# A two-layer graph convolution: other order for the last groups of each layer, a buffer of its own for the last pair, earlier loads for the next layer

**Profile.** How to read it: one execution, slowest core, us unless ns; L and a number is a source line. 1 busy time by engine, 2 the same in 40 slices (tenths; PEclk the granted TensorE clock), 3 DMA queues, 4 the chain that set the end, 5 groups by cost and what they waited for, 6 DMA issues and landing times.

```text
span 2159.9 us, 31683 instructions
## 1 busy us (share of the span) xinstructions
PE 1594.8 (74%) x7595; PEld 1335.0 (62%) x7595; DVE 1603.0 (74%) x2041; ACT 1429.3 (66%) x1702; POOL 1589.4 (74%) x1628
## 2 busy tenths in 40 slices
PE   5777777777787878888857776766766676776675
PEld 4666666666676766666646665655655555665565
DVE  5777787777777877787757777777777776777676
ACT  2667676767667767676736666766666666666666
POOL 3777777777777777777737777777777777777775
PEclk8888888878778778787768878888888888788887
DMA  7776666666666676666546666666666666666663
GB/s 224 195 172 163 172 162 172 166 164 162 170 162 171 161 173 160 172 159 173 152 116 156 163 155 166 161 159 160 159 162 158 157 161 154 166 158 161 154 166 100
DMA packets 155563, 350.92 MB, mean 162 GB/s; under 512 B 54032, under 2 KB 86160, under 8 KB 155408
## 3 DMA queue, kind: packets, MB, share of 16 engines
q0 software_dynamic: 77376, 211.39, 38.0%
q1 hardware_dynamic: 77744, 138.95, 26.9%
q10 hardware_dynamic: 416, 0.27, 0.0%
HBM read 332.77 MB, written 17.69 MB: 162 GB/s over the span
## 4 chain that ended last, share of the span: by engine, by line
POOL 29%; issue 20%; PE 19%; DMA 13%; DVE 9%; ACT 7%; SPq 2%; DVEq 1%; POOLq 0%; ACTq 0%
POOL gathered L574 29%; PE ps L1200 12%; DMA gathered<-source_table,src_i 8%; DVE work L867 5%; DMA src_i<-src_cols 4%; ACT ps L658 3%; PE ps L1221 3%; DVE message L887 3%; ACT ps L648 2%; PE ps L1248 1%; ACT ps L660 1%; PE ps L1251 1%; PE ps L1164 1%; DMA target_table<-work 0%; SPq L394 0%
## 5 line engine op out<-in xcount | busy, mean ns | idle before, releaser
L574 POOL DMA_INDIRECT gathered<-source_table,src_i x1612 | 1579.8, 980 | 551.6 <-issue 504.4
L1200 PE MATMUL ps<-right,left 128*128 128x256 f32 x3224 | 1056.4, 485 | 444.6 <-DVE message L887 423.0
L1200 PEld LDWEIGHTS ps<-right,left 128*128 128x128 f32 x3224 | 739.6, 240 | 621.9 <-DVE message L887 271.1
L658 ACT ACTIVATE ps<-work 128x1024 f32<-128x1024 f32 x404 | 414.4, 1026 | 676.0 <-DVE work L867 676.0
L867 DVE TENSOR_TENSOR work<-ps,gathered 128x1024 f32<-128x1024 f32 x404 | 490.3, 1214 | 150.3 <-DMA gathered<-source_table,src_i 103.3
L1221 PEld LDWEIGHTS ps<-onehot,message 128*128 128x128 f32 x3224 | 495.6, 222 | 35.0 <-DVE message L887 4.8
L876 DVE SCALAR_TENSOR_TENSOR work<-work,ps 128x1024 f32<-128x1024 f32 x404 | 488.4, 1209 | 29.1 <-issue 28.7
L1221 PE MATMUL ps<-onehot,message 128*128 128x64 f32 x3224 | 473.9, 297 | 4.2 <-DVE message L887 4.2
L660 ACT ACTIVATE ps<-ps 128x1024 f32<-128x1024 f32 x404 | 406.4, 1006 | 12.9
L664 ACT ACTIVATE ps<-ps 128x1024 f32<-128x1024 f32 x404 | 400.3, 991 | 0.1
L887 DVE TENSOR_TENSOR message<-ps,work 128x512 f32<-128x512 f32 x404 | 276.1, 684 | 136.5 <-ACT ps L648 136.2
(11 more groups left out here) (78 smaller groups left out, 271.8 us busy)
## 6 DMA issues: line engine op xcount, KB each, us to landing
dst_b<-dst_row SPq DMA_DIRECT2D x136, 384.0 KB
left<-edge_feats SPq DMA_DIRECT2D x136, 384.0 KB, 4.6
gathered<-source_table,src_i POOLq DMA_INDIRECT x1612
right<-target_table SPq DMA_DIRECT2D x136, 64.0 KB, 4.9
source_table<-pair_tables SPq DMA_DIRECT2D x33, 128.0 KB
target_table<-pair_tables SPq DMA_DIRECT2D x33, 128.0 KB
source_table<-gathered SPq DMA_DIRECT2D x5, 640.0 KB, 3.4
target_table<-work SPq DMA_DIRECT2D x5, 640.0 KB, 8.2
```

Source lines behind the costliest of these rows:

```text
L574: pool.indirect_dma_start(out=gathered[:, slot, k * C:(k + 1) * C], out_offset=None, in_=source_table[layer][0:nodes, :], in_offset=bass.I ...
L658: nc.scalar.activation(half, z[:, h, 0:width], ACT.Abs).then_inc(act_step, 1)
L1200: last = nc.tensor.matmul(ps[:, Z_AT[h] + k * C:Z_AT[h] + (k + 1) * C], left[:, q, e:e + P], right[:, layer, q, :], start=True, stop=True)
```

**Starting point.**

| what | value |
|---|---|
| median of 3 runs | 2161.98 us (2160.51 to 2165.83) |
| the profiled execution | 2161.7 us, span 2159.9 us |
| POOL (GpSimd) busy | 1589.4 us, 74%, nearly all in 1612 gathers of 980 ns (L574) |
| VectorE, TensorE, ScalarE busy | 1603.0, 1594.8, 1429.3 us |
| chain that ended last | POOL 29%, issue 20%, PE 19%, DMA 13%, DVE 9%, ACT 7% |
| between the layers, 1080 to 1100 us: POOL, PE, DVE, ACT busy | 0.00, 14.07, 13.53, 7.64 us |
| 1100 to 1120 us: the same | 10.38, 8.39, 6.33, 3.88 us |

**Reference program.**

```python
h = jnp.maximum(_layernorm(x, axis=-1), 0.0)              # 3125 nodes, 128 features
def _cgconv(x, src, dst, edge_attr, Wf, bf, Ws, bs, gamma, beta, rmean, rvar):
    z = jnp.concatenate([x[dst], x[src], edge_attr], axis=-1)      # 103125 edges, sorted by dst
    msg = jax.nn.sigmoid(z @ Wf + bf) * jax.nn.softplus(z @ Ws + bs)
    summed = jax.ops.segment_sum(msg, dst, num_segments=n)
    cnt = jax.ops.segment_sum(jnp.ones((dst.shape[0],), x.dtype), dst, num_segments=n)
    out = summed / jnp.maximum(cnt, 1.0)[:, None]
    out = (out - rmean) * jax.lax.rsqrt(rvar + BN_EPS) * gamma + beta
    return out + x
return x + layer2(layer1(h))                              # the same edges in both layers
```

**Change tried.** The last group's single quad is taken out of VectorE's common loop and put into another order with the quad before it. TensorE counts both last groups early (one into a bank of its own), makes the source part of the pair before the last ahead of the last quads' sums, and the two target parts after both source parts. The last pair's nodes go into `late_h`. SyncE issues the next layer's loads before the last four table stores, which now go source, source, target, target, their addresses read beforehand. ScalarE's order follows.

```diff
+        late_h = sb("late_h", [P, SPAN])
+        LATE_COUNT_AT = PART_AT[0]
...
                 if layer:
-                    sp.wait_ge(spread_ready, layer * GROUPS)
-                    sp.wait_ge(z_ready, layer * QL)
-                    for q in range(2):
+                    for g in range(2):
+                        sp.wait_ge(spread_ready, layer * GROUPS - 1 + g)
+                        load_targets(g, g)
+                    for g in range(2):
                         for h in range(QUADS):
-                            sp.wait_ge(rows_landed[3 * q + h], rows_value(layer - 1, q, h, slot_uses(q, h) - 1))
+                            sp.wait_ge(rows_landed[3 * g + h], rows_value(layer - 1, g, h, slot_uses(g, h) - 1))
+                        load_sources(layer, g, g, 0)
+                        sp.wait_ge(z_ready, layer * QL - 1 + g)
+                        load_feats(g, g)
+                    return
...
+            def store_late_output():
+                first = first_of(PAIRS - 1)
+                sp.wait_ge(pair_updated, 2 * PAIRS)
+                sp.wait_ge(pair_out_stored, (PAIRS - 1) * 16)
+                sp.dma_start(out[:, bass.ds(first, SPAN)], late_h[:, :]).then_inc(pair_out_stored, 16)
+
+            def store_late_tables():
+                firsts = [first_of(PAIRS - 2), first_of(PAIRS - 1)]
+                for t in range(2):
+                    stored = (sources_stored, targets_stored)[t]
+                    table = (source_table, target_table)[t][1]
+                    for k, tables in enumerate((pair_tables, late_tables)):
+                        sp.wait_ge(pair_taken, 2 * (PAIRS - 2) + (1 + k + 2 * t))
+                        sp.wait_ge(stored, (PAIRS - 2 + k) * 16)
+                        sp.dma_start(table[bass.ds(firsts[k], SPAN), :], tables[:, t, :]).then_inc(stored, 16)
...
-                        if not (known and g == 0 and h == 0):
+                        if not (known and g == 0 and h == 0) and not last:
                             gate(n - 1, (h - 1) % RING, QUAD)
...
                 def finish():
+                    gate((layer + 1) * QL - 2, RING - 1, QUAD)
                     gate((layer + 1) * QL - 1, 0, LAST_TILES)
                     if layer == 0:
                         for t in range(2):
-                            take_part(PAIRS - 2, t, LATE_AT[0][t], pair_tables)
-                        for t in range(2):
-                            take_part(PAIRS - 1, t, LATE_AT[1][t], late_tables)
+                            take_late(0, t, pair_tables)
+                            take_late(1, t, late_tables)
...
                 def finish():
...
+                    edge_onehot(LAST_GROUP, 1, LAST_TILES)
+                    update_pair(PAIRS - 2, bass.ds(before, SPAN))
+                    softplus(end - 2, RING - 1, QUAD)
+                    if layer == 0:
+                        add_counts(1, win, GROUPS, GROUPS - 2, LATE_COUNT_AT)
+                        add_counts(1, last, GROUPS, GROUPS - 1)
                     softplus(end - 1, 0, LAST_TILES)
+                    product(end - 2, RING - 1, QUAD, end - 4)
                     if layer == 0:
-                        add_counts(1, last, GROUPS, GROUPS - 2)
-                    add_sums(LAST_GROUP - 1, 0, win, end - 1)
-                    if layer == 0:
-                        add_counts(0, win, GROUPS - 1, GROUPS - 1)
-                        add_residual(PAIRS - 2, bass.ds(before, SPAN))
+                        bound_counts(PAIRS - 1, wide, GROUPS)
                     product(end - 1, 0, LAST_TILES, end - 3)
                     if layer == 0:
-                        bound_counts(PAIRS - 1, wide, GROUPS)
+                        add_residual(PAIRS - 2, bass.ds(before, SPAN))
                         invert_counts(PAIRS - 1, wide)
+                    add_sums(LAST_GROUP - 1, 0, win, end - 1)
                     add_sums(LAST_GROUP, 1, last, end)
                     mean_of_pair(PAIRS - 1, wide, GROUPS)
-                    update_pair(PAIRS - 1, wide)
+                    update_pair(PAIRS - 1, wide, late_h)
...
                 def finish():
                     g = LAST_GROUP
                     if layer == 0:
-                        count(g, 1, 2 * (PAIRS - 3) + 1, LAST_TILES)
+                        pe.wait_ge(onehot_ready, GROUPS)
+                        pe.wait_ge(sums_added, GROUPS - 2)
+                        count(g - 1, 0, 2 * (PAIRS - 3) + 1, GROUP, LATE_COUNT_AT)
+                        count(g, 1, None, LAST_TILES)
                     pe.wait_ge(messages_ready, QBASE + QL - 2)
                     add_up(g - 1, 0, 1)
+                    if layer == 0:
+                        make_part(PAIRS - 2, 0, LATE_AT[0][0])
                     pe.wait_ge(messages_ready, QBASE + QL - 1)
                     add_up(g - 1, 0, 2)
                     if layer == 0:
-                        for t in range(2):
-                            make_part(PAIRS - 2, t, LATE_AT[0][t])
-                        pe.wait_ge(counts_added, GROUPS - 1)
+                        pe.wait_ge(counts_added, GROUPS)
                     pe.wait_ge(messages_ready, QBASE + QL)
                     add_up(g, 1, 0)
                     if layer == 0:
-                        for t in range(2):
-                            make_part(PAIRS - 1, t, LATE_AT[1][t])
+                        make_part(PAIRS - 1, 0, LATE_AT[1][0], late_h)
+                        make_part(PAIRS - 2, 1, LATE_AT[0][1])
+                        make_part(PAIRS - 1, 1, LATE_AT[1][1], late_h)
```

More of the change, by code:

```diff
@@ L476, in step @@
                         load_targets(g + 3, 1 - q)
-                    if layer == 0 and q == 1 and not (known and g < 3):
+                    if layer == 0 and q == 1 and not (known and (g < 3 or g == LAST_GROUP)):
                         store_part(i - 1, 0, pair_tables)
@@ L490, in finish @@
                     if layer == 0:
-                        store_part(PAIRS - 2, 1, pair_tables)
-                        for t in range(2):
-                            store_part(PAIRS - 1, t, late_tables)
+                        store_late_tables()
                     else:
-                        store_output(PAIRS - 1)
+                        store_late_output()
                 return step, finish
@@ L652, in step @@
                     known = isinstance(g, int)
+                    last = known and g == LAST_GROUP
                     for h in range(quads_of(g)):
@@ L671, in finish, with take_late @@
                         for t in range(2):
-                            take_part(PAIRS - 2, t, LATE_AT[0][t], pair_tables)
-                        for t in range(2):
-                            take_part(PAIRS - 1, t, LATE_AT[1][t], late_tables)
+                            take_late(0, t, pair_tables)
+                            take_late(1, t, late_tables)
                 return step, finish
+            def take_late(k, t, tables):
+                act.wait_ge(pair_made, 2 * (PAIRS - 2) + (1 + k + 2 * t))
+                if k == 0:
+                    act.wait_ge((sources_stored, targets_stored)[t], 16 * (PAIRS - 2))
+                at = LATE_AT[k][t]
+                nc.scalar.activation(tables[:, t, :], ps[:, at:at + C], ACT.Copy).then_inc(pair_taken, 1)
             def take_part(pair, t, at, tables):
@@ L920, in add_sums, with add_counts @@
                         .then_inc(sums_added, 1)
-                def add_counts(q, win, counted, added):
+                def add_counts(q, win, counted, added, counts_at=None):
                     dve.wait_ge(group_counted, counted)
@@ L926, in add_counts @@
                         dve.wait_ge(counts_added, added)
-                    at = COUNT_AT[q]
+                    at = COUNT_AT[q] if counts_at is None else counts_at
                     nc.vector.tensor_tensor(counts[:, win], counts[:, win], ps[:, at:at + WINDOW], ALU.add)\
@@ L954, in mean_of_pair, with update_pair @@
                         .then_inc(pair_mean, 1)
-                def update_pair(pair, win):
+                def update_pair(pair, win, updated=pair_h):
                     dve.wait_ge(pair_mean, pair + (PBASE + 1))
@@ L962, in update_pair @@
                     elif layer == 0:
-                        dve.wait_ge(pair_made, 2 * pair)
+                        if updated is pair_h:
+                            dve.wait_ge(pair_made, 2 * pair)
                         dve.wait_ge(residual_added, pair)
@@ L967, in update_pair, with add_residual @@
                         dve.wait_ge(residual_added, PAIRS)
-                    else:
+                    elif updated is pair_h:
                         dve.wait_ge(pair_out_stored, 16 * pair)
                     nc.vector.scalar_tensor_tensor(
-                        out=pair_h[:, :], in0=mean[:, :], scalar=shift[:, layer:layer + 1],
+                        out=updated[:, :], in0=mean[:, :], scalar=shift[:, layer:layer + 1],
```

(41 more changed lines are left out.)

**Outcome.** Run time stayed within half a per cent, down by 0.42%.

| | before | after |
|---|---|---|
| median of 8 runs each, us | 2162.44 (2158.78 to 2165.83) | 2153.03 (2149.53 to 2155.34) |
| the profiled execution's span, us | 2159.9 | 2153.5 |
| GpSimd's stand between the layers, us | 28.43 | 23.26 |

The ratio is 0.9958, 95% interval 0.9946 to 0.9971: 0.42% faster, 9.4 us of the medians; the interval's ends are 6.3 and 11.7 us. A second set of runs of the changed kernel gave the same (2152.61 against 2162.84 us, 0.9959, 0.9943 to 0.9974).

A forecast was written before the change was run, and what follows sets the result against it. The prediction took the chain from the last messages to the last source store's landing as the bound: 2.1, 1.1 and 3.2 us saved (6.4), 0.3 given back, 0.6 at the end, so 6.7 off 2161.98: 2155.3 us, range 2151.5 to 2159.0.

The forecast's parts named there:

- The stretch between the layers is bound by the chain to the last source store's landing: Between the layers, GpSimd stands 28.43 us until the last source rows reach DRAM; each us removed starts layer 2 one earlier.
- The store lands 3.2 us sooner without loads in flight: Last source store between the layers: landing falls from 5.62 us with 1.5 MB of loads to 2.4 us, saving 3.2 us.
- The store goes out 1.1 us sooner because SyncE is free: Last source store's issue after its copy: 0.3 us in place of 1.4, loads gone ahead and addresses read, saving 1.1 us.
- TensorE reaches the last source part 2.1 us sooner, as the target part goes behind it: End of layer 1: the target part of the pair before the last moves behind the last source part, saving 2.1 us.
- The target tables come last, so 0.3 us is given back at the first products: Start of layer 2: first products come later with the target tables, giving back perhaps 0.3 us.
- At the end the address read early gives 0.6 us, the reordered quads nothing: End of layer 2: early reading of the output's address saves 0.6 us; reordered quads gain nothing, the last full quad's gate being later.
- The early loads may run into the last gathers: End of layer 1: early loads delay VectorE's last quads, costing some 9 us, near 2165 us; chance of slower 0.03.

**Why the prediction was right in direction and near in size.**

The forecast was 2155.3 us, 6.7 us off; the time was 2153.03 us, 9.4 us off (6.3 to 11.7 by the interval). The main cause of the gain is that GpSimd, whose gathers pace the layers, starts layer 2 earlier, because the store it waits for is issued sooner and lands sooner: its first gather came 20.85 us after VectorE's last addition of layer 1 before the change and 13.60 us after it with the change, 7.25 us. From there to the last addition of layer 2 it is 1040 us, before and after, and GpSimd stands no longer than 0.3 us between two gathers. That the time follows the first gather was shown: with the loads moved right ahead of the last source store, that gather came 7.6 us later and the kernel took 2160.28 us against 2152.61, 7.7 us more (6.5 by the ratios to the kernel before), and the intervals do not meet.

- **The stretch between the layers is bound by the chain to the last source store's landing.** It held, as above.
- **The store lands 3.2 us sooner without loads in flight.** It held: issue to first gather fell from 6.48 to 3.28 us, and the landing from 5.62 to 2.43 us. With only the loads put back behind the first of the four table stores, the same store landed in 5.77 us; with only the loads taken ahead in the old kernel it landed in 1.70 us and the kernel gained 5.2 us by the ratio (0.9976, 0.9965 to 0.9987). The Trainium skill, "DMA: Bandwidth & Descriptors", section "Issuing engines are not separate DMA queues", says that DMAs run on the same 16 DMA engines and interleave whoever issues them; the trace agrees as far as it goes, since stores and loads here both came from SyncE: the DMA engines were nearly full until 1.5 us before the store of 5.62 us was in, and empty but for table stores around the one of 2.43 us.
- **The store goes out 1.1 us sooner because SyncE is free.** It held: 1.26 us, as 1.43 us from the copy's end to the store's issue became 0.17. With only the loads taken ahead in the old kernel it was 0.86 us, so 0.57 us are the loads; the rest is put down to the addresses read early and the order of the stores, which were not run apart.
- **TensorE reaches the last source part 2.1 us sooner, as the target part goes behind it.** It held, and came to 2.79 us. With the target part put back alone the last nodes were 2.30 us later. The remaining half us fits the one-hot matrix of the last group, which VectorE now makes ahead of the softplus: it starts 0.60 us after the last addition and not 1.73, and TensorE's counts with it, 1.14 us earlier, of which the 12 more counts in that place take 0.64 back (0.91 us for 14, 0.27 us for 2). This was left out of the forecast.
- **The target tables come last, so 0.3 us is given back at the first products.** This step failed twice over. The first addition of layer 2 came 11.01 us behind the first gather and not 8.66, a delay of 2.35 us, and no cost of it shows: from first gather to last addition it was 1040.13 to 1040.94 us in three executions with such a delay, and 1039.24 to 1042.75 us in four without. A late start of the consumer is no loss while the producer that sets the pace does not wait for it.
- **At the end the address read early gives 0.6 us, the reordered quads nothing.** The address gave 0.7 us; the other order gave 0.3 us, since the last nodes came 7.72 us after the last addition of layer 2 and not 8.02. With the end of layer 2 put back alone both returned in the trace, while the time, 2155.11 us, does not resolve them. The forecast counted that the last full quad's gate comes later, and missed that the last product no longer waits for VectorE to add a sum first.
- **The early loads may run into the last gathers.** Nothing of it shows: the last two additions of layer 1 begin 4.46 us apart with and without, and the last one comes 6.58 to 9.70 us after the end of the last gather in five executions with the loads early, 6.12 to 9.35 us in three with them late.

So the terms of the traced pair add up to 7.25 and 1.0, 8.3 us, where 6.7 was forecast; the size was off by what TensorE and VectorE gave (0.7), SyncE (0.2), the delay without a cost (0.3), and the end (0.4). The rest to 9.4 us lies within the interval, which is 5.4 us wide: the time by itself does not tell 6.7 from 8.3. The sum is counted from the last addition of layer 1. In the traced pair that addition came 2.1 us later after the last gather than before the change, so GpSimd stood only 5.17 us less between the layers, and the spans differ by 6.4 us; in two more executions of the changed stretch it stood 6.5 and 7.9 us less. Of these 6.4 us another 0.9 us lay between the output store's issue and the end, 3.8 us against 2.9; the old kernel with the loads alone taken ahead took 2.4 us there, so whether the change has a part in it stays open. That the target part's place alone moves the time is also not shown: its 1.6 us at the first gather lie below what the runs resolve.

**What to carry to other kernels.**

Where one engine paces a phase and waits once for a small store, that store's landing is worth as much as any work on the chain: issue the bulk loads of the next phase early enough to have landed, not just ahead of it. (Putting them behind the last source store was not run.) Order the last work by what releases the pacing engine first, and let what only its consumers need come after, as long as they catch up. A gain of 0.1 to 0.2% is read from stations in the trace, counted from a common event; to show it in the time, make the suspected cost larger.

**What the runs showed of the hardware.**

The same 128 KB store from SyncE took 1.70 to 2.43 us to land with the DMA engines quiet (five executions), and 5.62, 5.77 and 6.43 us with some 1.5 MB of loads issued just ahead of it. It did not matter much how long ahead: 2.2 us between the end of the last load's issue and the store's issue gave 5.62 us, 1.3 us gave 5.77, 0.2 us gave 6.43. In all three the store was in 10.1 to 11.1 us after the first of these loads was issued, and 0.4 to 1.5 us after the DMA engines' busy share had fallen under a half: it landed when the loads were through. The Trainium skill, "DMA: Bandwidth & Descriptors", section "Anatomy of one DMA — SWDGE (gpsimd) path", fits a DMA on GpSimd's path as 2.0 us plus its bytes at 436 GB/s; by that an estimate for 128 KB is 2.3 us, and the quiet stores from SyncE lie between 0.6 us below it and 0.1 us above it.
